# Projection and first-FFN biases carried in a weight row, in an attention and mixture-of-experts kernel

## What was changed

The layer norm writes 127 features and sets feature 127 to 1.0. Since that feature is minus the sum of the others, row 127 of each weight is subtracted from the other rows, and the bias takes its place in row 127. For query, key and value this is done at the start by a product with the matrix `pivot` in PSUM; for the first FFN layers GpSimd subtracts the last column of the raw weights and writes the bias there, before TensorE transposes them; for the gate the last column becomes 0. The bias additions of VectorE (L1246, L1272) and the spread bias tiles go. Query and key leave PSUM in one ScalarE copy. ScalarE copies h3 out of PSUM (`copy_h3`, between the two heads' exponentials), and VectorE multiplies it with h1 in PSUM. The scaling of the values reads PSUM itself; the value projection stands one step later, in the step that uses it first; the clip of the linear half stands behind the scaling.

```diff
@@ -136,7 +136,8 @@
     SCATTER_STEPS = -(-2 * HT // SCATTERS)
     STATS_FIRST = 3
     STATS_PARTS = [slice(0, 2 * GROUP * STATS_FIRST), slice(2 * GROUP * STATS_FIRST, TILES)]
-    SMALL, CONSTS = 7, 7
+    SMALL, CONSTS = 4, 9
+    ROW = P - 1
     RT_CHOSEN, RT_COUNTED, RT_STEPS = 25, 37, 52
     x_rows = source.rearrange("b l d -> (b l) d")
...
@@ -386,11 +393,14 @@
             eng.wait_ge(rstd_done, 2 if g < 2 * STATS_FIRST else 4)
             eng.wait_ge(xg_in[g % 2], 16 * (g // 2 + 1))
+            eng.memset(xg[:, g % 2, :, ROW:P], 1.0)
             for t in range(GROUP):
                 n = g * GROUP + t
-                ins = eng.tensor_scalar(xg[:, g % 2, t, :], xg[:, g % 2, t, :], moments[:, n, 0:1], rstd[:, n:n + 1],
+                ins = eng.tensor_scalar(xg[:, g % 2, t, 0:ROW], xg[:, g % 2, t, 0:ROW], moments[:, n, 0:1], rstd[:, n:n + 1],
                                         ALU.subtract, ALU.mult)
             ins.then_inc(xn_done[g > 0], 1)
+
+        qkv_banks = [(p_qk, p_v), (p_o, p_acc), (p_qk, p_v)]
...
         block = ctx.enter_context(nc.Block())
...
             raw13, raw2 = bias13_raw, bias2[0]
+            for i, bias in enumerate((bq, bk, bv)):
+                sp.dma_start(qkv_bias[0][i:i + 1, :], bias.rearrange("h k -> (h k)").rearrange("(a n) -> a n", a=1)).then_inc(qkv_bias_raw_in, 16)
             for w, (routed, shared) in enumerate(((b1, sb1), (b3, sb3))):
-                sp.dma_start(raw13[w * NE:w * NE + E, :], routed).then_inc(bias_raw_in, 16)
-                sp.dma_start(raw13[w * NE + E:w * NE + NE, :], shared.rearrange("(a f) -> a f", a=1)).then_inc(bias_raw_in, 16)
+                sp.dma_start(raw13[w * NE:w * NE + E, :], routed).then_inc(bias13_in, 16)
+                sp.dma_start(raw13[w * NE + E:w * NE + NE, :], shared.rearrange("(a f) -> a f", a=1)).then_inc(bias13_in, 16)
             sp.dma_start(raw2[0:E, :], b2).then_inc(bias_raw_in, 16)
             sp.dma_start(raw2[E:NE, :], sb2.rearrange("(a f) -> a f", a=1)).then_inc(bias_raw_in, 16)
             for i, w in enumerate((Wq, Wk, Wv)):
-                sp.dma_start(raw[:, i, :].rearrange("p (h k) -> p h k", h=H), w.rearrange("h d k -> d h k")).then_inc(raw_qkv_in, 16)
+                sp.dma_start(raw[:, i, :].rearrange("p (h k) -> p h k", h=H), w.rearrange("h d k -> d h k")).then_inc(raw_qkv_in[i], 16)
             def load_w13(e):
                 for w, (routed, shared) in enumerate(((w1, sw1), (w3, sw3))):
...
-                sp.dma_start(bqk[:, j, :], bias.rearrange("(c u) k -> (u k) c", u=2), allow_slow_non_contiguous=True).then_inc(small_in, 16)
             sp.dma_start(gate_bb[:, :], gate_b.rearrange("(a e) -> a e", a=1).to_broadcast([P, E])).then_inc(small_in, 16)
             for k, bias in enumerate((bc, sb2)):
                 sp.dma_start(out_bias[:, k, :], bias.rearrange("(a e) -> a e", a=1).to_broadcast([P, P])).then_inc(small_in, 16)
-            sp.dma_start(bv_bb[:, :], bv.rearrange("h k -> (h k)").rearrange("(a n) -> a n", a=1).to_broadcast([P, H * DK])).then_inc(small_in, 16)
             load_x(1)
-            sp.wait_ge(bias_ordered, 1)
-            for w in range(2):
-                sp.dma_start(bias_dram[:, w, :], bias13[w * NE:(w + 1) * NE, :]).then_inc(bias_in_dram, 16)
-
-            def spread_bias(e0, e1):
-                src = bias_dram[e0:e1].rearrange("e w f -> (e w f)").rearrange("(a n) -> a n", a=1)
-                sp.dma_start(b13[:, e0 * 4 * P:e1 * 4 * P], src.to_broadcast([P, (e1 - e0) * 4 * P])).then_inc(b13_in[e0 == 0], 16)
+            sp.wait_ge(qkv_bias_hi, 1)
+            sp.wait_ge(qkv_bias_lo, 1)
+            for part in range(2):
+                sp.dma_start(wqkv[part][ROW:P, :, :].bitcast(F32), qkv_bias[1 + part][:, :].bitcast(F32)).then_inc(qkv_bias_in, 16)
             sp.wait_ge(zeroed, 1)
             sp.wait_ge(bias_hi, 1)
...
                 sp.dma_start(b2r[row:row + 1, :].bitcast(F32).rearrange("p (e d) -> p e d", e=NE), bias2[1 + part][:, :].bitcast(F32)).then_inc(bias_in, 16)
-            sp.wait_ge(bias_in_dram, 32)
-            spread_bias(E, NE)
-
             sp.wait_ge(zeroed_dve, 1)
             sp.dma_start(xn_dram[TOKENS:TOKENS + P, :], zeros[:, :]).then_inc(sum_init, 16)
...
@@ -509,8 +512,6 @@
                         store_xnT(g)
                     if STEPS * b + s in range(6, 10):
                         init_sum(STEPS * b + s - 6)
-                    if STEPS * b + s == 16:
-                        spread_bias(0, E)
                     e = w13_at(b, s)
                     if e is not None and e + 2 < E:
                         sp.wait_ge(wT_done, e + 2)
...
@@ -557,7 +558,12 @@
             pool.wait_ge(zeroed, 4)
             pool.affine_select(out=ident[:, :], in_=ident[:, :], compare_op=ALU.not_equal, fill=1.0, base=0,
                                pattern=[[-1, P]], channel_multiplier=1).then_inc(consts, 1)
-
+            pool.wait_ge(consts, 1)
+            pool.affine_select(out=pivot[:, :], in_=ident[:, :], compare_op=ALU.is_gt, fill=-1.0, base=ROW,
+                               pattern=[[0, P]], channel_multiplier=-1).then_inc(consts, 1)
+            pool.wait_ge(consts, 2)
+            pool.affine_select(out=pivot[:, ROW:P], in_=pivot[:, ROW:P], compare_op=ALU.is_gt, fill=0.0, base=ROW,
+                               pattern=[[0, 1]], channel_multiplier=-1).then_inc(consts, 1)
             pool.affine_select(out=mask[:, 0:P], in_=mask[:, 0:P], compare_op=ALU.is_ge, fill=MASKED, base=0,
                                pattern=[[1, P]], channel_multiplier=-1).then_inc(consts, 1)
@@ -573,6 +579,24 @@
             pool.wait_ge(consts, CONSTS)
             for h in range(HALVES):
                 pool.dma_start(slots_dram[h].rearrange("(p j) c -> p (j c)", p=P), empty.rearrange("p j c -> p (j c)")).then_inc(slots_init, 16)
+
+            def fix_w13(e):
+
+                n = 0 if e == E else e + 1
+                pool.wait_ge(raw_13_in[1 if e == E else e % 2], 32 if e == E else 32 * (e // 2 + 1 + e % 2))
+                pool.wait_ge(b13T_ready, 1)
+                w = w13_raw(e)
+                pool.tensor_tensor(w[:, :, :, 0:ROW], w[:, :, :, 0:ROW], w[:, :, :, ROW:P].to_broadcast([P, 2, 2, ROW]),
+                                   ALU.subtract).then_inc(raw_13_less, 1)
+                pool.wait_ge(raw_13_less, n + 1)
+                pool.tensor_copy(w[:, :, :, ROW], b13T[:, :, :, e]).then_inc(raw_13_fixed, 1)
+
+            fix_w13(E)
+            pool.wait_ge(first_raw_in, 32)
+            pool.tensor_tensor(gate_raw[:, 0:ROW], gate_raw[:, 0:ROW], gate_raw[:, ROW:P].to_broadcast([E, ROW]), ALU.subtract).then_inc(gate_less, 1)
+            pool.wait_ge(gate_less, 1)
+            pool.memset(gate_raw[:, ROW:P], 0.0).then_inc(gate_fixed, 1)
+            fix_w13(0)
             def scatter_slots(h, part, first):
@@ -636,6 +660,9 @@
                     g = group_at(b, s, 0)
                     if g is not None:
                         normalise(pool, g)
+                    e = w13_at(b, s + 1)
+                    if e:
+                        fix_w13(e)
                     nxt = unit(b, s + 2)
                     if s + 2 < STEPS and nxt.routed:
                         gather(nxt)
...
@@ -683,9 +710,11 @@
                 load_stats(g)
             take_root(0)
-            act.wait_ge(raw_qkv_in, 48)
             for i in range(3):
-                act.activation(wqkv[0][:, i, :], raw[:, i, :], ACT.Copy).then_inc(qkv_hi, 1)
+                act.wait_ge(qkv_turned, i + 1)
+                for k, bank in enumerate(qkv_banks[i]):
+                    ins = act.activation(wqkv[0][0:ROW, i, 512 * k:512 * (k + 1)], bank[0:ROW, :], ACT.Copy)
+                ins.then_inc(qkv_hi, 1)
             split_w13(E, p_s[0])
             halve_w2(E, 1, p_h, 1)
             act.activation(gateT[:, 0, :], p_h[:, P:P + E], ACT.Copy).then_inc(gate_hi, 1)
@@ -698,9 +727,7 @@
             def qk_evac(b, p):
                 act.wait_ge(qk_proj, PAIRS * b + p + 1)
-                for j in range(2):
-                    ins = act.activation(qk[:, p % 2, j, :], p_qk[:, j * L:(j + 1) * L], ACT.Identity, bias=bqk[:, j, p:p + 1])
-                ins.then_inc(qk_ready, 1)
+                act.activation(qk[:, p % 2, :, :].rearrange("p j l -> p (j l)"), p_qk[:, :], ACT.Copy).then_inc(qk_ready, 1)
             def exps(b, p, hh):
@@ -724,6 +751,12 @@
             def split_xu(u):
                 act.wait_ge(xuT_done, u.r + 1)
                 act.activation(xuT[0][:, u.q, :], p_o[:, L:L + P], ACT.Copy).then_inc(xuT_hi, 1)
+
+            def copy_h3(u):
+                if u.n >= 2:
+                    act.wait_ge(hgl_done, u.n - 1)
+                act.wait_ge(h_done, u.n + 1)
+                act.activation(h3[:, u.q, :], p_h[:, 2 * P:4 * P], ACT.Copy).then_inc(h3_ready, 1)
             def tanh(u):
                 act.wait_ge(g_ready, u.n + 1)
@@ -753,6 +786,8 @@
                         evac_aT(unit(b, s - 1))
```

(133 more changed lines are left out.)

## The program it belongs to

```python
x = source                                    # 32 x 256 x 128, float32
xn = (x - mean(x)) / sqrt(var(x) + 1e-5)      # over the last axis; no scale, no shift
x = x + attn(xn) + ffn(xn)

def attn(source):                             # H = 16 heads, DK = 64
    q = einsum('bld,hdk->bhlk', source, Wq) + bq
    k = einsum('bld,hdk->bhlk', source, Wk) + bk
    v = einsum('bld,hdk->bhlk', source, Wv) + bv
    scores = q @ k^T / sqrt(64), masked above the diagonal
    attn = softmax(scores, axis=2)            # over the queries, not over the keys
    return concat_heads(attn @ v) @ Wc + bc

def ffn(x):                                   # 8 experts, top 2, and one shared expert
    logits = xt @ gate_w.T
    scores = softmax(logits); idx = top_k(scores + gate_b, 2)
    cw = scores at idx, 0 elsewhere
    h1 = xt @ w1[e].T + b1[e];  h3 = xt @ w3[e].T + b3[e]
    a = swiglu(h1 * h3);        y = a @ w2[e].T + b2[e]
    routed = sum over e of cw[e] * y[e]
    shared = swiglu((xt @ sw1.T + sb1) * (xt @ sw3.T + sb3)) @ sw2.T + sb2
    return routed + shared
```

## Where the time went without the edit

| | before |
|---|---|
| time, median of 3 | 1247.76 us (1246.29 to 1248.24) |
| time of the profiled execution | 1246.93 us |
| its span | 1245.2 us |
| TensorE (PE) busy | 1142.0 us, 92% |
| VectorE (DVE) busy | 1004.2 us, 81% |
| ScalarE (ACT) busy | 925.4 us, 74% |
| GpSimd (POOL) busy | 632.8 us, 51% |
| chain that ended last | PE 65%, DVE 13%, issue 8%, ACT 4%, POOL 4% |

### One profiled run, no edit

The page is one execution under the profiler, slowest core; times in us unless marked ns, Lnnn a source line. Parts: engine busy times, 40 slices in busy tenths (PEclk is TensorE's granted clock), DMA queues, the critical chain, the costliest instruction groups (busy, mean ns, idle before and its releaser), DMA issues.

```text
span 1245.2 us, 33331 instructions
## 1 busy us (share of the span) xinstructions
PE 1142.0 (92%) x9202; PEld 958.3 (77%) x9202; DVE 1004.2 (81%) x4430; ACT 925.4 (74%) x3571; POOL 632.8 (51%) x669
## 2 busy tenths in 40 slices
PE   1889798799999999999999999999999999999996
PEld 1778676678888878888888888888888888888874
DVE  5687977968888888888888888888888888888863
ACT  2677576577787877777777777777777777778774
POOL 1334277775776667645444545454545444555300
PEclk9999899899999999999999999999999999999998
DMA  9686431012222222222122232122222222222121
GB/s 216 187 275 186 136 99 36 14 20 32 35 28 32 35 34 36 38 27 37 31 37 35 35 94 38 29 36 34 37 27 37 32 33 35 36 27 38 25 67 18
DMA packets 93855, 71.13 MB, mean 57 GB/s; under 512 B 19959, under 2 KB 86974, under 8 KB 93406
## 3 DMA queue, kind: packets, MB, share of 16 engines
q0 software_dynamic: 38208, 23.38, 15.2%
q1 hardware_dynamic: 47150, 41.45, 11.4%
q10 hardware_dynamic: 8320, 4.19, 1.3%
HBM read 42.33 MB, written 35.03 MB: 62 GB/s over the span
## 4 chain that ended last, share of the span: by engine, by line
PE 65%; DVE 13%; issue 8%; ACT 4%; POOL 4%; SPq 2%; DMA 2%; DVEq 0%; POOLq 0%; ACTq 0%
PE p_s L932 12%; PE p_o L959 12%; PE p_acc L969 6%; PE p_qk L796 4%; PE p_qk L798 3%; PE p_t L893 3%; PE p_qk L797 3%; PE p_h L796 3%; DVE masked_s L1236 3%; PE p_h L797 3%; ACT probs L713 3%; PE p_h L798 3%; PE p_t L906 2%; PE p_v L798 2%; PE p_v L796 2%
## 5 line engine op out<-in xcount | busy, mean ns | idle before, releaser
L713 ACT ACTIVATE probs<-masked_s,neg_max 128x256 f32<-128x256 f32 (+1 forms) x1024 | 455.4, 447 | 171.2 <-DVE neg_max L1236 169.4
L1236 DVE CUSTOM_DVE_ANT_0 masked_s<-p_s,mask 128x256 f32<-128x256 f32 (+1 forms) x1024 | 304.5, 352 | 48.1 <-PE p_s L932 46.5
L623 POOL DMA_INDIRECT sum_dram<-yu,slot x144 | 229.8, 1596 | 189.9 <-ACT yu L742 140.0
L959 PE MATMUL p_o<-probs,vs 128*64 128x256 f32 (+1 forms) x2048 | 224.3, 339 | 53.6 <-DVE vs L1258 35.5
L608 POOL DMA_INDIRECT xu<-xn_dram,slot x144 | 150.0, 1042 | 208.2 <-PE p_o L861 103.7
L932 PE MATMUL p_s<-qk 64*128 64x256 f32 (+1 forms) x2048 | 238.7, 352 | 0.1
L959 PEld LDWEIGHTS p_o<-probs,vs 128*64 128x64 f32 x2048 | 131.3, 136 | 125.1 <-DVE vs L1258 76.2
L702 ACT ACTIVATE qk<-p_qk,bqk 128x256 f32<-128x256 f32 x512 | 212.8, 471 | 5.9 <-DMA bv_bb<-in_L_attn_bv 4.2
L932 PEld LDWEIGHTS p_s<-qk 64*128 64x128 f32 x2048 | 177.9, 187 | 34.9 <-issue 3.4
L1272 DVE TENSOR_TENSOR hb<-p_h,b 128x512 f32<-128x512 f32 x208 | 143.1, 688 | 69.4 <-PE p_h L798 68.8
L713 ACT ACTIVATION_READ_ACCUMULATOR probs<-masked_s,neg_max 128x1 f32 x1024 | 193.9, 189 | 0.0
(11 more groups left out here) (154 smaller groups left out, 2373.2 us busy)
## 6 DMA issues: line engine op xcount, KB each, us to landing
xnT_dram<-xnT SPq DMA_DIRECT2D x32, 256.0 KB, 3.0
xT<-xnT_dram SPq DMA_DIRECT2D x30, 256.0 KB
xg<-in_L_attn_source SPq DMA_DIRECT2D x16, 256.0 KB, 3.8
xs<-in_L_attn_source ACTq DMA_DIRECT2D x8, 512.0 KB, 6.1
xn_dram<-xg SPq DMA_DIRECT2D x16, 256.0 KB, 4.2
sum_dram<-yout POOLq DMA_DIRECT2D x32, 128.0 KB
xu<-xn_dram,slot POOLq DMA_INDIRECT x144, 2.6
sum_dram<-yu,slot POOLq DMA_INDIRECT x144
```

Of the source, the lines that this page charges most:

```text
L623: pool.indirect_dma_start(out=sum_dram[:, :], out_offset=bass.IndirectOffsetOnAxis(ap=slot[:, u.j, 0:1].bitcast(U32), axis=0), in_=yu[:, u ...
L713: ins = act.activation(probs[:, p % 2, hh, cols], masked_s[:, p % 2, hh, cols], ACT.Exp, bias=neg_max[:, p % 2, hh, kt:kt + 1], scale=-1.0 ...
L959: ins = pe.matmul(p_o[rows, kt * P:L], vs[:, p % 2, kt, rows], probs[:, p % 2, hh, QOFF[kt]:QOFF[kt] + QCOLS[kt]], start=(kt == 0), stop=( ...
L1236: ins = dve.tensor_tensor_reduce(out=masked_s[:, p % 2, hh, cols], in0=p_s[hh][:, cols], in1=mask[:, 0:QCOLS[kt]], scale=-SCALE, scalar=-M ...
```

## Measured

Slower: a run takes 1.7% more time than it did.

The changed kernel takes 1267.24 us, median of 4 (1266.0 to 1271.25), against 1247.03 us before (1244.82 to 1248.24, 4 runs). The ratio is 1.0168, 95% interval 1.015 to 1.0187: 1.7% slower, where 1231 us was forecast. The profiled execution took 1268.33 us, its span is 1266.6 us.

The account below looks back on a forecast made before the run. The prediction took TensorE to bound the kernel, so only its idle time could shrink: 1247.8 less 17 us before the values product, with the start even, gives 1231 us, range 1214 to 1250.

Parts of the forecast that it names:

- TensorE bounds the kernel where the change acts: From 300 to 1180 us TensorE is busy 849.5 of 880 us, so at most 30.5 us can be won there.
- ScalarE has the room, 695 of 880 us: ScalarE, busy 695 of 880 us, can take a 128x256 PSUM copy per unit, about 366 ns each, 76 us in all.
- way to the other side: Copy delays second exponentials in waiting units; a quarter of 76 us reaches TensorE, start grows 4 us: about 1270 us; slower 0.19.
- The likelier half: Half of the slowdown to about 1270 us was called likelier, put at 1255 us; slower overall 0.19.
- The bias additions taken off VectorE: 688 ns from each of 208 units and 684 ns every second step, 231 us of VectorE, most off the path.
- The third of the wait ahead of the values product, 17 us: Of TensorE's 53 us wait before the values product, a third goes: some 10 us in the full stage, 7 early.
- The start was taken as even: At the start, 4.2 us of spread-bias wait goes, but weight rows, pivot products and GpSimd's corrections come in: even.
- 7 us to win in the early stage: Early stage, where VectorE's additions lie in series with the scaling: 7 of the 17 us gain.

## Looking back

### Why the prediction was wrong

**The main cause.** The change put ScalarE's copy of h3, 377 ns, ahead of the second head's exponentials, on a closed loop: VectorE masks, ScalarE takes exponentials, evacuates and takes the second head's exponentials, VectorE inverts their sums, scales the values, finishes the FFN unit and masks the next step. With the same copy made by VectorE, and nothing else different, the kernel took 1229.5 us against 1267.2, so the copy on ScalarE, ahead of those exponentials, cost 37.8 us. The rest of the change won 17.6 us, and the difference is the 20 us by which the kernel is slower; 18.9 us of it lie in sequences 6 to 29. The other way round, a second 368 ns copy on ScalarE, added at this place to the kernel before, cost 24 us (1270.9 against 1247.1 us). Whether the copy would cost less at another place on ScalarE was not tried.

**TensorE bounds the kernel where the change acts: half wrong.** It was read from a busy share of 97% in the full stage (849.5 of 880 us); the chain, 65% TensorE, said the same. The steps alternated: odd ones waited for TensorE, 5.00 us from masking to masking, even ones for the loop, 4.39 us, with the next masking starting in the moment in which VectorE's last product of the step ended. TensorE filled its time by running ahead in the short steps. The trace before held the signs, ScalarE's largest wait and VectorE's second largest (us, times, longest):

```profile
ACT probs L713 <- DVE neg_max L1236: 169.4, 252, 3.8
...
DVE rdenom L1251 <- ACT probs L713: 59.3, 85, 3.3
```

ScalarE waited for VectorE's maxima in 252 of 256 steps and VectorE for ScalarE's sums in 85 of them: a loop, with engines 74% and 81% busy. The Trainium skill, Perfetto Trace Analysis, section Identifying the Most-Contended Engine, takes the engine of the highest occupancy and has that one optimized first, with TensorE judged by its rate of work and by the busy share of its weight loads instead of its products. The changed kernel's trace does not bear it out: the weight loads are busy for 76% (the products for 92%), ScalarE for 70% and VectorE for 67%, yet the two less busy engines set its time.

**ScalarE has the room, 695 of 880 us: the step that failed.** A sum of busy time says nothing of the place. ScalarE was idle ahead of the first exponentials, waiting for the masking, and never between the first and the second head's; the copy went there, and pushed the second exponentials from 2.05 to 2.32 us after the masking. The prediction saw the place, as its way to the other side, but let only a quarter of the copies' 76 us reach the end; 37.8 of 78.5 us did. That this way was put at about 1270 us, near the 1267 measured, is luck of two sizes: it took 19 us for the copy, 4 for the start and nothing won back, where the runs show 37.8 us lost and 17.6 won. The likelier half of it would be 1259 us, not the 1255 given. The Trainium skill, Perfetto Trace Analysis, section Optimizing Scalar/DVE Operations, says that where VectorE is saturated, offloading to ScalarE may make sense. VectorE was hardly saturated here: it was 81% busy and waited 69 us ahead of the very additions that went; the offload cost 37.8 us.

**The bias additions taken off VectorE: right that most was hidden; in the order that the kernel had, all of it was.** The prediction priced 231 us of VectorE and took 17 us of gain from a VectorE set free. With h3 copied by VectorE, and then an addition of the old size in each unit in place of that copy (143.6 us of VectorE), the kernel took 1229.7 us against 1229.5: the size of the FFN's addition was worth nothing, as it ran while VectorE waited for the second exponentials. With all parts of the change but ScalarE's copy and the new order, the kernel was level with before (ratio 0.9992, 0.9977 to 1.0008).

**The third of the wait ahead of the values product, 17 us: the size was met by luck, for another reason.** With h3 copied by VectorE the kernel took 17.6 us less than before. That comes with VectorE's order, which the prediction put at nothing. The same kernel with the old order took 15.6 us more, and the new order alone, put into the kernel before, gained 8.8 us. The prediction took the scaled values for what that product waited for; in the short steps of the kernel before it starts 0.10 us behind the split of the gathered rows, and 0.50 us behind the scaling. The new order puts the split right behind the scaling, and the product starts 0.3 to 0.5 us earlier in the step. The split was not moved alone, so that all of the gain is its own is argued. What the weight rows add is the rest: with the new order, 1238.8 us with all bias additions and 1229.5 us without them; with the old order nothing that can be told from zero. Which instruction gives these 9 us was not separated; in the traces the masking returns in the odd steps after 4.57 us with the additions and 4.54 without, and in the even ones, which carry the addition of the values' bias, after 4.68 and 4.57.

**The new order beside the copy: a second loss.** Once the loop sets the step, what counts is VectorE's own tail from reciprocal to masking. It is 1.47 us in the new order and 1.15 in the old, since the new one puts dependent instructions next to each other: the last product starts 0.32 us behind the gate that it needs, against 0.20 us behind the split in the old order, and the clip, which was free between the reciprocal and the scaling, now adds 0.13 us. With the old order restored and the copy left on ScalarE the kernel took 1255.7 us, 11.5 us less.

**The start and the early stage.** The start was taken as even: the first scores come 3.2 us earlier (33.0 instead of 36.2 us), where ScalarE had waited 4.2 us for the spread bias of the values and TensorE now waits 2.4 us for the weight rows; the 6 sequences in which the weights of the experts are prepared take 5.3 us more, where the prediction had 7 us to win in the early stage. The traces of the other kernels, one each, say what it is not: with h3 copied by VectorE these sequences take 241.5 us too, with VectorE's old order beside it 236.2 us, as before the change, and with the old order but the copy left on ScalarE 240.2 us. GpSimd's corrections of the weights are in all of these, so no cost of theirs shows here; either the copy on ScalarE or the new order takes 4 to 5 us.

### What to carry to other kernels

Before moving work to an engine because it has idle time, find the idle time in the step: put the instruction where that engine waits (which no run here tried), not between two of its instructions that another engine's next piece of work depends on. Two engines that each wait for the other in every step form a loop; add up its pieces over one step, and compare it with the busiest engine's work per step, separately for the long and the short steps. Judge an order of instructions again after every change of what bounds the kernel: here the same reordering was worth 15.6 us on one side and cost 11.5 us on the other.

### What the runs showed of the hardware

- A VectorE instruction that needs the result of the one directly ahead starts later than an independent one. In the changed kernel's trace the reciprocal (128x4) and the scaling behind it start 0.21 us apart; with the linear clip between them (the old order with the copy on ScalarE) they start 0.21 us apart as well (706.76 and 706.97), so that the clip, 0.20 us by itself, was free. The last product (act_a) starts 0.32 us behind the gate (tg) that it needs (709.82 to 710.14), and 0.20 us behind the split, which it does not need, in the old order (707.51 to 707.71).

```profile
708.94 0.18 DVE L1294 RECIPROCAL rdenom<-denom 128x4 f32<-128x4 f32 x1 [0.18 <-ACT probs L740]
709.15 0.42 DVE L1301 TENSOR_TENSOR vs<-p_v,rdenom 128x256 f32<-128x256 f32 x1
...
709.82 0.29 DVE L1324 SCALAR_TENSOR_TENSOR tg<-th,gmin 128x128 f32<-128x128 f32 x1
710.14 0.29 DVE L1332 SCALAR_TENSOR_TENSOR act_a<-lclip,tg 128x128 f32<-128x128 f32 x1
```

```profile
706.76 0.18 DVE L1294 RECIPROCAL rdenom<-denom 128x4 f32<-128x4 f32 x1 [0.18 <-ACT probs L740]
706.86 0.20 DVE L1319 TENSOR_SCALAR lclip<-hgl 128x128 f32<-128x128 f32 x1
706.97 0.42 DVE L1301 TENSOR_TENSOR vs<-p_v,rdenom 128x256 f32<-128x256 f32 x1
...
707.51 0.28 DVE L1308 TENSOR_TENSOR xuT<-p_o,xuT 128x128 fp32r<-128x128 f32 x1
707.71 0.28 DVE L1332 SCALAR_TENSOR_TENSOR act_a<-lclip,tg 128x128 f32<-128x128 f32 x1
```

  The Trainium skill, Perfetto Trace Analysis, section Per-instruction lifecycle: what the profiler-reported window actually captures, puts the end of a VectorE instruction, as reported, at the acknowledgement of its last write, and has the semaphore sent then; by that, a dependent instruction waits for the whole reported duration and an independent one does not. The trace agrees: 0.21 us behind an instruction of 0.18 us when dependent, 0.10 us (706.76 to 706.86) when not.
- A ScalarE copy of 368 to 377 ns delays what follows by 0.27 us, the distance between starts, both in the changed kernel and in the kernel before with the second copy.
